# SyncE waits for fc_t ahead of the long vector rows and the adjacency; wider first products, more warm-up, split w_hh, last sum in three pieces

**Trace summary.** How to read it: one execution, slowest core, us unless ns; L and a number is a source line. 1 busy time by engine, 2 the same in 40 slices (tenths; PEclk the granted TensorE clock), 3 DMA queues, 4 the chain that set the end, 5 groups by cost and what they waited for, 6 DMA issues and landing times.

```text
span 214.5 us, 3616 instructions; the slowest of 8 cores (210.7 to 214.5 us)
## 1 busy us (share of the span) xinstructions
PE 204.5 (95%) x1481; PEld 189.2 (88%) x1481; DVE 164.1 (77%) x302; ACT 71.4 (33%) x144; POOL 7.8 (4%) x17
## 2 busy tenths in 40 slices
PE   8799699999999999999999999999999999999990
PEld 8797699999999999999999999999777888886760
DVE  0614997999999999999998767574722599995374
ACT  2320744040120124130220310011658988844231
POOL 0420000000000000000000000002210000000000
PEclk9959999999999999999999999999999999999997
DMA  5999005812020300102000000000000000000002
GB/s 148 280 321 342 28 6 192 352 34 76 0 101 0 98 3 38 63 0 98 5 0 0 3 0 3 0 0 0 3 0 0 3 2 0 0 0 3 0 0 98
DMA packets 3120, 12.32 MB, mean 57 GB/s; under 512 B 352, under 2 KB 672, under 8 KB 2464
## 3 DMA queue, kind: packets, MB, share of 16 engines
q1 hardware_dynamic: 2880, 11.80, 16.3%
q10 hardware_dynamic: 224, 0.30, 0.4%
HBM read 11.53 MB, written 0.56 MB: 56 GB/s over the span
## 4 chain that ended last, share of the span: by engine, by line
PE 91%; DMA 4%; DVE 3%; issue 1%; ACT 1%; SPq 0%; DVEq 0%
PE banks L462 54%; PE banks L511 11%; PE banks L565 6%; PE banks L547 5%; DMA fc_t<-in_fc_t 4%; PE banks L535 2%; PE banks L481 2%; PE banks L405 1%; PE banks L393 1%; PE banks L394 1%; PE banks L392 1%; PE banks L373 1%; PE banks L353 1%; PE banks L486 1%; DVE ring L1056 1%
## 5 line engine op out<-in xcount | busy, mean ns | idle before, releaser
L462 PE MATMUL banks<-values,ring 128*128 128x129 f32 x1024 | 116.3, 275 | 1.9 <-DVE ring L870 1.9
L462 PEld LDWEIGHTS banks<-values,ring 128*128 128x128 f32 x1024 | 115.2, 192 | 2.3 <-ACT values L632 2.1
L870 DVE SCALAR_TENSOR_TENSOR ring<-r_row,p_col,adj_t 128x1024 f32<-128x1024 f32 (+2 forms) x80 | 80.8, 1066 | 8.8 <-PE banks L462 7.5
L644 ACT ACTIVATE values<-banks,v_col 128x128 f32<-128x128 f32 x48 | 13.0, 382 | 31.3 <-PE banks L394 31.3
L893 DVE SCALAR_TENSOR_TENSOR y<-banks,rden,y 128x128 f32<-128x128 f32 x64 | 17.5, 343 | 0.4
L511 PE MATMUL banks<-conv_hi 128*128 128x512 f32 x34 | 13.8, 405 | 0.0
L511 PE MATMUL banks<-conv_hi,conv_lo 128*128 128x512 f32 x34 | 13.4, 395 | 0.0
L598 ACT ACTIVATE values<-v_col 128x8 f32<-128x8 f32 x8 | 1.4, 213 | 33.7 <-PE banks L394 33.1
L511 PE MATMUL banks<-conv_lo,conv_hi 128*128 128x512 f32 x30 | 11.8, 394 | 0.0
L954 DVE TENSOR_TENSOR ring<-ring,adj_t 128x1024 f32<-128x1024 f32 x8 | 9.8, 1222 | 1.2 <-ACT ring L740 1.2
L963 DVE TENSOR_TENSOR kern_lo_tiles<-ring,kern_hi_tiles 128x1024 fp32r<-128x1024 f32 x8 | 9.8, 1222 | 0.0
(11 more groups left out here) (162 smaller groups left out, 229.3 us busy)
## 6 DMA issues: line engine op xcount, KB each, us to landing
adj_t<-in_adj_t SPq DMA_DIRECT2D x4, 1024.0 KB, 14.6
r_row<-r_rows SPq DMA_DIRECT2D x7, 512.0 KB, 3.7
layer<-in_raw SPq DMA_DIRECT2D x1, 1472.0 KB, 11.0
fc_t<-in_fc_t SPq DMA_DIRECT2D x1, 512.0 KB, 7.6
fp<-in_fp SPq DMA_DIRECT2D x1, 512.0 KB, 8.3
out_t<-ring SPq DMA_DIRECT2D x2, 256.0 KB, 2.0
late<-in_late SPq DMA_DIRECT2D x1, 368.0 KB, 11.4
x_in<-in_x SPq DMA_DIRECT2D x1, 256.0 KB, 4.2
```

The lines of the kernel that those rows point to most:

```text
L462: last = pe.matmul(o_block(j, i), block(scores, first + i), values[h % 4][:, t, :], start=(t == 0 and i % 3 == 0), stop=(t == T - 1), skip ...
L644: act.activation(values[h % 4][:, t, 0:D], slot_b[:, (2 * i + h % 2) * D:(2 * i + h % 2 + 1) * D], ACT.Copy, scale=v_col[:, t, h:h + 1]).t ...
L870: dve.scalar_tensor_tensor(out=ring[:, tile_slot(j, t), cols], in0=r_row[h % R_ROWS][:, cols], scalar=p_col[:, t, h:h + 1], in1=adj_t[:, t ...
```

**Old kernel.**

| what | us |
|---|---|
| time, median of 3 runs (lowest, highest) | 215.68 (215.22, 215.99) |
| time of the profiled execution | 216.29 |
| its span, slowest core (core 5), granted clock 0.977 | 214.5 |
| span of core 7, granted clock 0.993 | 210.7 |
| TensorE busy (core 5) | 204.5, 95% |
| VectorE busy (core 5) | 164.1, 77% |
| chain that ended last: TensorE, DMA, VectorE | 91%, 4%, 3% |
| fc_t, issue to landing (cores 5, 7) | 7.6, 6.1 |
| adjacency, four issues to landing (core 5) | 10.5 to 19.2 |
| granted clock, 10 to 16 us (core 5) | 0.50 |
| granted clock, 10 to 16 us (core 7) | 1.00 |
| x first read by VectorE (cores 5, 7) | 4.99, 5.91 |

**Reference program.**

```python
# layer one, per head: feat = h @ fc_w + fc_b
q = feat_proj @ q_w + q_b
k = feat_proj @ k_w + k_b
logits = q + jnp.swapaxes(k, -1, -2)
masked = leaky_relu(logits + (1.0 - adj) * NEG)
out = sigmoid(concat_heads(softmax(masked) @ feat_proj) @ fp_w + fp_b + h)
# layer two
x_conv = relu(bn2(conv2(relu(bn1(conv1(h)))) + h))
A = exp(-squared_distance(h @ w_se.T + b_se))
x_nmp = A @ relu(h @ w_msg.T + b_msg)
gi = concat([x_conv, x_nmp]) @ w_ih.T + b_ih
gh = h @ w_hh.T + b_hh
r = sigmoid(gi_r + gh_r)
z = sigmoid(gi_z + gh_z)
n = tanh(gi_n + r * gh_n)
x = x + (1.0 - z) * n + z * h
```

**Change tried.** The order of the vector table is changed so that kq_w comes first, and the first eight products move 64 columns, of which two are used. Four more warm-up products wait for the second set of moments of the first layer norm. SyncE waits for fc_t to land before it issues the long rows of vecs and the adjacency. w_hh is split by ScalarE and VectorE, h1_t by GpSimd, and the hidden products are three split passes. The z gate and the last sum are in three pieces of 512, 256 and 256 tokens, with the last formula rearranged so that the sum with x1 needs no n. Some buffers move in memory.

```diff
@@ -36,7 +37,7 @@
 SLOPE = 0.01
 HALF_C = math.exp(30.0)
 HALF_SPAN = (1.0 - SLOPE) / 2
-WARM_UP = 18
+WARM_UP = (18, 4)
...
@@ -54,13 +55,14 @@
 
 VEC = {}
 _at = 0
-for _name, _cols in (("ident", P), ("fcb", H), ("kq_w", 2), ("qk_b", 2), ("bn", 8), ("b_gate", 6), ("b_dist", 2),
+for _name, _cols in (("kq_w", 2), ("ident", P), ("fcb", H), ("qk_b", 2), ("bn", 8), ("b_gate", 6), ("b_dist", 2),
                      ("dist_scale", 2), ("minus_lo", 2), ("fp_b", D), ("b_msg", D)):
     VEC[_name] = (_at, _at + _cols)
     _at += _cols
 VEC_COLS = _at
 VEC_FIRST = VEC["fp_b"][0]
 KQ = 2 * H
+KQ_WIDE = P // 2
 LATE = {"w_msg": (0, D), "conv1": (D, 2 * D), "w_dist": (2 * D, 2 * D + FEATURES),
         "w_hh": (2 * D + FEATURES, 2 * D + FEATURES + 3 * D)}
 LATE_COLS = 2 * D + FEATURES + 3 * D
...
@@ -178,8 +186,7 @@
         o_ps = [banks[:, 0:3, :], banks[:, 3:6, :]]
         slot_b = bank_pair(6)
         q0_ps = bank_pair(1)
-        w_kq_ps, bias_ps = banks[:, 5, 3 * P:3 * P + KQ], banks[:, 4, 0:H]
-        kq_cols = w_kq_ps.rearrange("p (i h) -> p h i", i=2)
+        w_kq_ps, bias_ps = banks[:, 5, :].rearrange("p (h c) -> p h c", h=H), banks[:, 4, 0:H]
         w_first_ps = banks[:, 0, 0:2 * D]
         kt_ps, km_ps = banks[0:H, 0, 2 * P:3 * P], banks[:, 0, 3 * P:3 * P + H]
         kqv_ps = banks[:, 3:6, 0:3 * (KQ + D)].rearrange("p b (k c) -> p b k c", k=3)
...
@@ -191,8 +198,10 @@
         conv2_ps = [banks[:, 3, :], banks[:, 0, :]]
         dist_ps = [bank_pair(1), bank_pair(4)]
         x1_turn_ps, nmp_ps = bank_pair(6), bank_pair(6)
-        gate_h_ps, gate_r_ps, gate_z_ps = bank_pair(1), bank_pair(4), bank_pair(6)
+        gate_h_ps, gate_r_ps = bank_pair(1), bank_pair(4)
         gate_n_ps = [banks[:, 0, :], banks[:, 3, :]]
+        gate_z_pieces = [(slice(0, HALF), banks[:, 6, :]), (slice(HALF, HALF + QUARTER), banks[:, 7, 0:QUARTER]),
+                         (slice(HALF + QUARTER, N), banks[:, 1, 0:QUARTER])]
 
         def first_values(t):
             return kqv_ps[:, t // 3, t % 3, KQ:]
...
@@ -293,6 +304,7 @@
             sp.dma_start(vecs[:, 0:VEC_FIRST], vecs_in[:, 0:VEC_FIRST]).then_inc(vecs_loaded[0], 16)
             sp.dma_start(fc_t.rearrange("p h i -> p (h i)"), fc_t_in).then_inc(fc_loaded, 16)
             sp.dma_start(fp.rearrange("p h d -> p (h d)"), fp_in).then_inc(fp_loaded, 16)
+            sp.wait_ge(fc_loaded, 16)
             sp.dma_start(vecs[:, VEC_FIRST:], vecs_in[:, VEC_FIRST:]).then_inc(vecs_loaded[1], 16)
             for i in range(T // 2):
                 sp.dma_start(adj_t[:, 2 * i:2 * i + 2, :], adj_t_in[:, 2 * i:2 * i + 2, :]).then_inc(adj_loaded[i], 16)
@@ -308,10 +320,10 @@
                 if h == R_ROWS - 1:
                     sp.dma_start(raw, raw_in).then_inc(raw_loaded, 16)
                     sp.dma_start(late[:, :], late_in).then_inc(late_loaded, 16)
-            for i in range(2):
+            for i, (cols, _) in enumerate(gate_z_pieces):
                 sp.wait_ge(out_ready, i + 1)
-                sp.dma_start(half(out, i), half(out_t, i)).then_inc(out_stored[i], 16)
-            for i in range(2):
+                sp.dma_start(out[:, cols], out_t[:, cols]).then_inc(out_stored[i], 16)
+            for i in range(len(gate_z_pieces)):
                 sp.wait_ge(out_stored[i], 16)
 
         @blk.gpsimd
@@ -339,11 +351,18 @@
             rstd(1, 0)
             rstd(1, 1)
 
+            pool.wait_ge(h1_t_ready, 2)
+            pool.tensor_copy(h1_hi[:, 0:N], h1_t[:, :]).then_inc(h1_hi_ready, 1)
+            pool.wait_ge(h1_hi_ready, 1)
+            pool.tensor_tensor(h1_lo[:, 0:N], h1_t[:, :], h1_hi[:, 0:N].bitcast(F32), ALU.subtract).then_inc(h1_split, 1)
+
         @blk.tensor
         def _(pe):
 
             pe.wait_ge(consts_ready, 1)
-            for _ in range(WARM_UP):
+            for i in range(sum(WARM_UP)):
+                if i == WARM_UP[0]:
+                    pe.wait_ge(ln[0]["s_mv"], 2)
                 pe.matmul(block(slot_b, 0), ones[:, :], ones[:, :], start=True, stop=True)
 
             def turn_h0(part):
@@ -402,7 +421,7 @@
             pe.wait_ge(vecs_loaded[0], 16)
             pe.wait_ge(fc_loaded, 16)
             for h in range(H):
-                last = pe.matmul(kq_cols[:, h, :], fc_t[:, h, :], vec("kq_w"), start=True, stop=True)
+                last = pe.matmul(w_kq_ps[:, h, :], fc_t[:, h, :], vecs[:, 0:KQ_WIDE], start=True, stop=True)
             last.then_inc(kq_product, 1)
             turn_h0(0)
             score_bias()
@@ -568,7 +587,8 @@
                             last.then_inc(done, 1)
 
             def hidden(g):
-                return [(w_hh[:, g * D:(g + 1) * D], h1_t)]
+                w_hi, w_lo = w_hh_hi[:, g * D:(g + 1) * D], w_hh_lo[:, g * D:(g + 1) * D]
+                return [(w_hi, h1_hi), (w_hi, h1_lo), (w_lo, h1_hi)]
 
             def halves(slot):
                 return [half(slot, 0), half(slot, 1)]
@@ -586,11 +606,19 @@
             for m in range(T):
                 pass_messages(m)
             pe.wait_ge(kern_ready, T)
+            pe.wait_ge(w_hh_split, 1)
+            pe.wait_ge(h1_split, 1)
             gate(halves(gate_h_ps), hidden(2), [], gate_h_product)
             pe.wait_ge(x_conv_ready, 2)
             gate(halves(gate_r_ps), hidden(0) + from_in(0, 0), from_in(0, 1), gate_r_product, by_halves=True)
             gate(gate_n_ps, from_in(2, 0), from_in(2, 1), gate_n_product, by_halves=True)
-            gate(halves(gate_z_ps), hidden(1) + from_in(1, 0), from_in(1, 1), gate_z_product, by_halves=True)
+            for i, (cols, slot) in enumerate(gate_z_pieces):
+                if i == 2:
+                    pe.wait_ge(gh_ready, 1)
+                terms = hidden(1) + from_in(1, 0) + from_in(1, 1)
+                for n, (w, v) in enumerate(terms):
+                    last = pe.matmul(slot, w, v[:, cols], start=(n == 0), stop=(n == len(terms) - 1))
+                last.then_inc(gate_z_product, 1)
 
         @blk.scalar
         def _(act):
@@ -606,7 +634,7 @@
                                           scale=ln[0]["rstd"][:, t:t + 1])
                 last.then_inc(h0_act_ready, 1)
             act.wait_ge(kq_product, 1)
-            copy(w_kq, w_kq_ps).then_inc(w_kq_ready, 1)
+            copy(w_kq.rearrange("p (i h) -> p h i", i=2), w_kq_ps[:, :, 0:2]).then_inc(w_kq_ready, 1)
             act.wait_ge(h0_turned, 1)
             act.activation(half(h0_t, 0), half(slot_b, 0), ACT.Relu).then_inc(h0_t_ready[0], 1)
             act.wait_ge(w_product, 1)
@@ -678,6 +706,8 @@
                     copy(conv2_hi[:, :, :].rearrange("p k o -> p (k o)"), taps_raw).then_inc(split_hi_ready, 1)
                 elif k == 3:
                     copy(w_ih_hi[:, :, :].rearrange("p i n -> p (i n)"), ih_raw).then_inc(split_hi_ready, 1)
+                    act.wait_ge(late_loaded, 16)
+                    copy(w_hh_hi[:, :], w_hh).then_inc(w_hh_hi_ready, 1)
 
             def tanh_y(part):
                 act.wait_ge(head_added, JOBS_DONE[part])
@@ -758,10 +788,9 @@
                 act.wait_ge(n_added, i + 1)
                 act.activation(half(r_gate, i), half(r_gate, i), ACT.Tanh, bias=b_gate_in[:, 0, 2:3])\
                    .then_inc(n_ready, 1)
-            for i in range(2):
+            for i, (cols, slot) in enumerate(gate_z_pieces):
                 act.wait_ge(gate_z_product, i + 1)
-                act.activation(half(z_gate, i), half(gate_z_ps, i), ACT.Tanh, bias=b_gate[:, 1:2], scale=0.5)\
-                   .then_inc(z_tanh_ready, 1)
+                act.activation(z_gate[:, cols], slot, ACT.Tanh, bias=b_gate[:, 1:2], scale=0.5).then_inc(z_tanh_ready, 1)
 
         @blk.vector
         def _(dve):
@@ -1003,6 +1032,9 @@
                     add_output_bias()
                     split_lo(1, w_ih_lo[:, :, :].rearrange("p i n -> p (i n)"), ih_raw,
                              w_ih_hi[:, :, :].rearrange("p i n -> p (i n)"))
+                elif j == 5:
+                    dve.wait_ge(w_hh_hi_ready, 1)
+                    dve.tensor_tensor(w_hh_lo[:, :], w_hh, w_hh_hi[:, :].bitcast(F32), ALU.subtract).then_inc(w_hh_split, 1)
                 elif j == JOBS_DONE[0] - 1:
                     dve.wait_ge(x_half_ready, 1)
                     first_output(0)
@@ -1032,8 +1064,7 @@
                    .then_inc(nmp_ready, 1)
 
             dve.wait_ge(x1_t_ready, 1)
-            dve.scalar_tensor_tensor(out=kept[:, :], in0=h1_t[:, :], scalar=0.5, in1=x1_t[:, :], op0=ALU.mult,
-                                     op1=ALU.add).then_inc(kept_half_ready, 1)
+            dve.tensor_tensor(kept[:, :], h1_t[:, :], x1_t[:, :], ALU.add).then_inc(kept_ready, 1)
 
             dve.wait_ge(gh_ready, 1)
             for i in range(2):
@@ -1044,19 +1075,17 @@
                 dve.wait_ge(gate_n_product, i + 1)
                 dve.wait_ge(rgh_ready, i + 1)
                 dve.tensor_tensor(half(r_gate, i), gate_n_ps[i], half(gh_half, i), ALU.add).then_inc(n_added, 1)
-            dve.wait_ge(kept_half_ready, 1)
```

(30 more changed lines are left out.)

**Forecast.** TensorE was taken to wait for weights first, then run nearly gapless, so front savings move the end. Front leaves 211.3 us of span, the end takes off 2.2, giving 209.1; with 1.8 between span and time, 211.0 us, range 209.3 to 213.2.

**Effect.** Faster: a run takes 1.5% less time than it did.

With the whole change the kernel takes 212.02 us (median of 4 runs, 211.85 to 212.28) against 215.45 for the kernel before (median of 4, 214.32 to 215.99): a ratio of 0.9849, 95% interval 0.9807 to 0.9891. The profiled execution took 212.10 us with a span of 210.3 on its slowest core, core 3. These are the spans and granted clocks of four of its cores.

A forecast was written before the change was run, and what follows sets the result against it.

The forecast's parts named there:

- The end, forecast at 2.2 us: Last stage: split w_hh saves 1.0 us over six halves, shorter operations behind the last product another 1.2.
- The added warm-up and the wider products keep the clock: Before attention: they fill TensorE's idle stretch, so core 5 loses its slow stretch (10 to 16 us) and comes near core 7.
- Holding back the adjacency brings fc_t a microsecond sooner: At the start: a later adjacency frees the queues, so fc_t lands about 1 us sooner, at 8.2 instead of 9.22.
- The front leaves every core near 211.3 us of span, against 214.5: Up to the first attention product: earlier fc_t and no slow stretch bring every core's span near 211.3 us, from 214.5.
- its way to the other side: Late adjacency or a clock fall in another gap: front loses 3 us more than it gains, 216.5 us; slower given 0.03.
- The added warm-up delays the cores that had no slow stretch, by about 0.6 us: Core 7: warm-up waits for second moments, products start 1 us later than 7.84; some 0.6 us of that remains.
- the front's term: The part of the sum before attention: span of the slowest core from 214.5 us to near 211.3.

The follow-up runs named there:

- the front alone: Vector order, 64-column products, four more warm-up products and SyncE's wait put on the kernel before; w_hh and last sum as before: 214.47 us, ratio 0.9967.
- the three variants that kept both: Whole change without SyncE's wait, 212.21 us; whole change with eight products filling the later gap, 211.69; only the front's edits on the kernel before, 214.47.

**Why the prediction was right, and where its sum was wrong.**

The forecast was 211.0 us, 209.3 to 213.2, faster; 212.02 was measured. Direction and range held, but the sum put the larger part of the gain in the wrong place.

The main cause of the measured outcome is the end of the program: the split products with w_hh and the last sum in three pieces. With these alone, on the front of before, the kernel took 211.99 us, as with the whole change, where the kernel before took 214.52 beside it. With the front alone it took 214.47 against 214.97 for the kernel before, a ratio of 0.9967 (0.9939 to 0.9995).

- *The end, forecast at 2.2 us: right.* The traces show 2.4: 0.96 for w_hh, where 1.0 was forecast (three split passes for one float32 pair), and 1.40 behind the last pass, where 1.2 was. The reason was the forecast one: only a quarter of the tokens is left behind the last product, and VectorE's last operations take 0.42 us each instead of 0.69.

- *The added warm-up and the wider products keep the clock where it fell to 0.50 between 10 and 16 us: right.* Five of eight cores had that fall in the profile before, none in the profile after, and none in the profiles of the three variants that kept both. With either of the two left out, short falls came back on two or three cores.

- *Holding back the adjacency brings fc_t a microsecond sooner: wrong.* From issue to landing fc_t took 6.63 us in the mean of the cores before, 6.51 after and 6.66 with the wait alone taken out; that kernel took 212.21 us. The prediction counted the adjacency as taking time from fc_t, but SyncE issued it behind fc_t in any case, at 3.2 us against 1.6. The Trainium skill, in "DMA: Bandwidth & Descriptors", section "Queues, rings and completion order", says that each engine consumes the descriptors of a ring in order. The unchanged 6.5 to 6.7 us agree with that, but no run tested the order itself. The adjacency, issued 5 to 6 us later, was never waited for either.

- *The front leaves every core near 211.3 us of span, against 214.5: this is the step that failed.* With the front alone, the slowest core had 212.3 to 213.6 us. The forecast of the chain itself was good: the slowest core begins attention at 21.46 us, where 21.6 was implied. But three things were left out of the sum. First, the gap ahead of the first score tile lasts 1.9 us on every core, and the clock falls behind it on some: the first 32 attention passes took 5.45 us instead of 3.81 on three of eight cores, and these are the slowest. The prediction had a fall in another gap as its way to the other side, at 3 us and as unlikely; it came on three cores, at 1.64. With the gap filled by eight products no core of the profiled execution fell, and seven of eight spans were 208.1 to 208.4. Second, the profiled execution of before was one of its longer ones: 216.29 us, with a core at 24.76, where the executions range from 214.13 to 216.53. A gain read from that core alone is more than the median can show. Third, the metric is the slowest of eight cores, and the cores take turns: taking away the early fall leaves the next cause (the later fall, a late fc_t, a late x) to set the end. Three cores of the profile before had only a short early fall and began attention at 22.3 to 22.8 us; the three slow cores after begin at 20.8 to 21.5 and then lose 1.64, which puts them no earlier.

- *The added warm-up delays the cores that had no slow stretch, by about 0.6 us: nearly right.* Among cores with a mean clock above 0.994 the mean span is 207.96 us with the end alone and 208.45 with the whole change, 0.5 longer; with the added products alone left out it is 208.1, so some 0.35 of it is theirs. The prediction took the second normalisation to end at 10.8 us on core 7 before; that is VectorE's half, and ScalarE's ends at 11.19. Such cores are not the slowest, so the delay costs little, until x is late: one core on which x was first read at 7.4 us started its score weights at 10.89.

In the two profiled executions the sum closes: the slowest core begins attention 3.30 us sooner, the later fall gives back 1.64, and the end takes off 2.36, together 4.0, where the span fell by 4.2, from 214.5 to 210.3. So the front gave about half of the 3.2 us put down for it, even against the long execution that the forecast started from, and about half a microsecond in the median. That 212.02 still lies inside the range is owed to the width of the range and to an end that gave 0.2 us more than forecast, not to the front's term. What the front does change is the range: the executions of before above 215.4 us (13 of 28) have no counterpart in the 12 runs with the front alone, and 213.1 us still came in two of six runs with the end alone, where the four of the whole change stay within 212.28.

**What to carry to other kernels.**

Before taking a gain from the slowest core of one profile, look at what the other seven cores would leave as the end, and at the spread of the executions: where a clock fall moves from core to core, removing one place of it shows the next. A gap ahead of dense work can cost twice, as the wait (1.9 us here) and as slow passes behind it (1.64 us more on three of eight cores), so filling the first gap calls for a look at the second. And work saved at the end of the program stays saved on whichever core ends last: with the new front, cores at a mean clock above 0.994 took 210.8 us in the mean with the old end and 208.45 with the new one, of which the short tail behind the last product is the larger part.

**What the runs showed of the hardware.**

Gaps of the same length do not always have the same effect: behind the 1.9 us before attention the clock fell from 1.00 to 0.50 (2.4 to 1.2 GHz) on three cores of eight in the profile after and stayed at 1.00 on the other five, with the same instructions. Which cores fall changes from execution to execution; what decides it stays open. The early fall was less open: in the profile before it came on exactly the five cores on which TensorE had waited 1.2 to 2.0 us for fc_t ahead of the two-column products, and on none of the three on which it had not. A wait alone does not decide it: with the end alone changed, six cores waited, 0.4 to 2.0 us, and three fell. After the change three cores still waited for fc_t, 0.24 to 0.85 us, behind more warm-up and ahead of wider products, and none fell there. The time for x to land also differs: VectorE first read it between 3.95 and 5.11 us on the eight cores after the change, and at 7.38 on one core of the run with the gap filled; nothing in that kernel's edit, which lies behind that point, explains it.
